# Adding a bias to X on GpSimd in the prologue instead of in the first node layer

## The chip, the cores and the metric

The kernel runs on one core of a Trainium2 chip. What is compared is device time in microseconds (us), as the median of several runs. PE is TensorE (matmuls and transposes), DVE is VectorE, ACT is ScalarE, POOL is GpSimd, and SP is SyncE, which here only issues transfers.

## The reference

Four graph layers over one graph of 1250 nodes (512 features) and 21250 edges. The change concerns the first one, where the bias `b4` is added to the node product and the sum to `x`:

```python
edge_feat = concatenate([x[src], x[dst], edge_attr], axis=-1)
h = mish(edge_feat @ W1 + b1)
messages = mish(h @ W2 + b2)
agg = segment_sum(messages, dst)
u = mish(concatenate([x, agg], axis=-1) @ W3 + b3)
y = x + (u @ W4 + b4)
L0 = layernorm(y) * gamma + beta
x = layernorm(x + L0)          # then layers L1, L2, L3 on x
```

`b4` has 512 elements. The node rows are padded to 1280 and lie in ten row tiles of 128x512.

## The kernel before, in words

One program, one instruction stream for each engine, written by hand; the engines meet only at semaphores. Nothing is scheduled by a planner: each engine runs its stream in the order in which the code is written, and each transfer queue starts its transfers in the order of issue.

**Prologue** (`prepare`, the first 97 us). The ten tiles of `x` are read into `X`, and PE turns each (L500). For each tile PE forms three products: P = x W1a (stored to `p_dram`), Q = x W1b + b1 (to `q_dram`), and for the last six tiles x W3a + b3 (to `z0_dram`). A product is 12 matmuls (hi and lo parts of both operands, L508), into one of two buffers `ps_o`. ACT evacuates P (L477); DVE evacuates Q with `b1` added (L421) and the last six with `b3` added (L434). The evacuations go to four slots `o_sb`, and SP stores each slot (L282, `store`), so a slot is free again only when the store four places earlier has landed (`slot_free`). PE may start Q product r only when evacuation r-2 is done. Between the Q evacuations DVE also forms the lo part of W2 and of the edge weight (L425, L428), each a subtraction of two SBUF tiles.

SP issues, on its one queue: x, the indices, W3, then P store 0 to 9 with loads of `b1`, W2, and the edge weight between them; after P store 7 it loads `b2` (L307) and `b3` (L308); then come the Q stores, the stores of xT and those of the last six tiles. POOL sets a few constants and then waits for all P stores. It gathers rows of `p_dram` for edge blocks 0 and 1 (eight indirect transfers, L230), waits for all Q stores, and gathers rows of `q_dram` on top of them. PE's first edge block starts when the first four of these have landed.

**Edge phase** (to about 849 us): 42 blocks of 512 edges.

**First node layer** (`first_layer`, to about 1005 us). SP loads `b4`, broadcast to 128 partitions (L1222). POOL adds it to the ten tiles of `X` (L1369, semaphore `xb_ready`); between the fifth and sixth it issues the load of W1l of the next layer (L1372). It then computes `bet - b4` (L1374) when the vectors have landed, and after that u = Z*TH (`u_of`, L1361) and `X + (bet - b4)` (`with_beta`, L1365), ten of each. DVE splits the weights (L1393), takes the lo parts of turned tiles (L1397), reduces the counts (L1430), adds the node products (L1441) and later `y_in = ps_y + X` (L1492), for which it waited for `xb_ready`.

In the code: x tile r of `X` is `X[:, cols(r)]`, and `h1` is a buffer of the edge phase whose slices serve as index scratch in the prologue.

Of the kernel before, what the change touches and what calls it, by code (L numbers as in the profile page):

```python
# [9 lines left out]
ALU = mybir.AluOpType  # L10
# [4 lines left out]
D = 512  # L15
KD = D // P
E = 21250
ED = 64
R = -(-N // P)
# [97 lines left out]
def cols(r, n=D):  # L117
    return bass.ds(r * n, n)


def gnn(nc, x, src, dst, eaT, w0a, w0b, w0c, b01, w02, b02, w03, b03, w04, b04, g0, be0,
# [7 lines left out]
    with top:  # L129
# [52 lines left out]
        with ExitStack() as edges:  # L182

            wc_hi, wc_lo = sb("wc_hi", [P, D], F32R, edges), sb("wc_lo", [P, D], F32R, edges)
            b2 = sb("b2", [P, D], F32, edges)
            ea_raw = sb("ea_raw", [P, 2, BE], F32, edges)

            ea_parts, ea_low = sb("ea_parts", [P, BE], F32R, edges), sb("ea_low", [P, BE], F32R, edges)
            oh_src = sb("oh_src", [P, 2, TE, NC], F16, edges)
            agg_sb = sb("agg_sb", [P, 2, D], F32, edges)  # L190
            relT = sb("relT", [P, TE, NB], F32, edges)
            srcT = sb("srcT", [P, TE, NB], F32, edges)
            qT = sb("qT", [P, TE, NB], F32, edges)
            idx_all = sb("idx_all", [P, NB * 2 * TE], I32, edges)
            base_f = sb("base_f", [1, NB], F32, edges)
            base_i = sb("base_i", [1, NB], I32, edges)
            npass = sb("npass", [1, 1], I32, edges)
            iota_src = sb("iota_src", [P, NC], F16, edges)
            x2 = sb("x2", [P, 2, TE * D], F32, edges)
            w3_hi, w3_lo = sb("w3_hi", [P, KD, D], F32R, edges), sb("w3_lo", [P, KD, D], F32R, edges)  # L200
            ea_in = [edge_sem(f"edge_ea_in{i}") for i in range(2)]
            prep_sems = []

            def prep_sem(name):
                prep_sems.append(sem(name, edges))
                return prep_sems[-1]
            prepare_programs, prepared = prepare(nc, sb, pb, prep_sem, ident, eps_col, half_pi, relT, srcT, qT, idx_all, base_f, base_i, npass, iota_src,
                    X, w_raw, agg_sb[:, 0, :], h1, wA_hi, wA_lo, w3_hi, w3_lo, wc_hi, wc_lo, b2, b3, x, src, dst, w0a, w0b, w0c, b01, w02, b02, w03, b03,
                    p_dram, q_dram, z0_dram, xT_dram, agg_dram, adj_dram, zero_out, zero_agg, p_in, q_in, eaT, ea_raw, ea_in, x2)
            edge_programs = edge_phase(nc, sb, pb, sem, edge_sem, prep_sems, prepare_programs, prepared, ident, half_pi, relT, srcT, qT, idx_all, base_f, base_i, npass, iota_src,  # L210
                       h1, Y, w_raw, b3, wA_hi, wA_lo, w3_hi, w3_lo, wc_hi, wc_lo, b2, agg_sb, p_dram, q_dram, agg_dram, adj_dram, eaT, xT_dram,
                       w03, w04, w3b_in, w4_in, zero_out, zero_agg, p_in, q_in, ea_raw, ea_in, x2, z0_dram, z_in, ea_parts, ea_low, oh_src, adj_summed, agg_summed)
# [24 lines left out]


def prepare(nc, sb, pb, prep_sem, ident, eps_col, half_pi, relT, srcT, qT, idx_all, base_f, base_i, npass, iota_src,
            X, w_raw, zeros, h1, w2_hi, w2_lo, w3_hi, w3_lo, wc_hi, wc_lo, b2, b3, x, src, dst, w0a, w0b, w0c, b01, w02, b02, w03, b03,  # L240
            p_dram, q_dram, z0_dram, xT_dram, agg_dram, adj_dram, zero_out, zero_agg, p_in, q_in, eaT, ea_raw, ea_in, x2):


# [3 lines left out]
    with ExitStack() as ctx:  # L247
# [6 lines left out]
        w_hi, w_lo = sb("w_hi", [P, 2 * KD, D], F32R, ctx), sb("w_lo", [P, 2 * KD, D], F32R, ctx)  # L254
        b1 = sb("b1", [P, D], F32, ctx)
        xT_hi, xT_lo = sb("xT_hi", [P, R, D], F32R, ctx), sb("xT_lo", [P, R, D], F32R, ctx)
        o_sb = x2[:, 1, :].rearrange("p (u d) -> p u d", u=OUTS)
        ps_idx, ps_row = pb("ps_idx", [P, 3, TE, NB], ctx), pb("ps_row", [P, 2, 64], ctx)
        ps_t = [pb(f"ps_t{i}", [P, D], ctx) for i in range(2)]
        ps_o = [pb(f"ps_o{i}", [P, D], ctx) for i in range(2)]  # L260
        (z_ready, iota_ready, pass_known, ident_ready, b_in, b2_in, b3_in, idx_in, pad_set, dve, w_hi_ready, w_lo_ready, idx_tr, idx_ready, t_ready, hi_ready,
         lo_ready, m_out, p_evac, q_evac, z_evac, w2_in, w2_split, w2_low, w3_in, w3_split, w3_low, xT_out, turn) = [
            prep_sem("prep_" + n) for n in (
                "z_ready", "iota_ready", "pass_known", "ident_ready", "b_in", "b2_in", "b3_in", "idx_in", "pad_set", "dve", "w_hi_ready", "w_lo_ready", "idx_tr",
                "idx_ready", "t_ready", "hi_ready", "lo_ready", "m_out", "p_evac", "q_evac", "z_evac", "w2_in", "w2_split",
                "w2_low", "w3_in", "w3_split", "w3_low", "xT_out", "turn")]
        w_in = [prep_sem(f"prep_w_in{k}") for k in range(KD + 1)]
        x_in = [prep_sem(f"prep_x_in{r}") for r in range(R)]
        st_out = [prep_sem(f"prep_st_out{u}") for u in range(OUTS)]
# [7 lines left out]
        def prepare_sync(sp):  # L277
# [19 lines left out]
            for r in range(R):  # L297
                sp.wait_ge(p_evac, r + 1)
                store(p_dram, r, r, st_out[r % OUTS])
                if r == 3:  # L300
                    sp.dma_start(b1[:, :], bcast(b01)).then_inc(b_in, 16)
                if r == 5:
                    sp.dma_start(w2_raw[:, :, :], by_slices(w02)).then_inc(w2_in, 16)
                    for half in range(2):
                        sp.dma_start(wc_raw[half * ED:(half + 1) * ED, :], w0c).then_inc(w2_in, 16)
                if r == 7:
                    sp.dma_start(b2[:, :], bcast(b02)).then_inc(b2_in, 16)  # L307
                    sp.dma_start(b3[:, :], bcast(b03)).then_inc(b3_in, 16)  # L308
            for r in range(R):
# [12 lines left out]
        def prepare_gpsimd(pool):  # L322
# [10 lines left out]
            g.memset(zeros, 0.0).then_inc(z_ready, 1)  # L333
            g.iota(iota_src[:, :], pattern=[[1, NC]], base=0, channel_multiplier=0, allow_small_or_imprecise_dtypes=True).then_inc(iota_ready, 1)

            for m in range(R):
                wait(st_out[m % OUTS], 16 * (m // OUTS + 1))
            wait(w_lo_ready, 2 * KD)
# [201 lines left out]
                    pe.wait_ge(z_evac, i - 1)  # L540
                product(2 * R + i, r, w3_hi, w3_lo, 0, w3_low if i == 0 else None)

        return (prepare_sync, prepare_gpsimd, prepare_vector, prepare_scalar, prepare_tensor), (b2_in, xT_out, iota_ready, pass_known, st_out)


def edge_phase(nc, sb, pb, sem, edge_sem, sems_to_clear, prepare_programs, prepared, ident, half_pi, relT, srcT, qT, idx_all, base_f, base_i, npass, iota_src,
# [11 lines left out]
    with ExitStack() as ctx:  # L558
# [38 lines left out]

        raw = [w_raw[:, i * KD:(i + 1) * KD, :] for i in range(2)]
        prepare_sync, prepare_gpsimd, prepare_vector, prepare_scalar, prepare_tensor = prepare_programs
        b2_in, xT_out, iota_ready, pass_known, st_out = prepared  # L600

        def parts_stored(eng):

# [134 lines left out]
        def edges_vector(dve_):  # L738
# [2 lines left out]
            dve_.wait_ge(xT_out, 32)  # L741
            dve_.wait_ge(iota_ready, 1)
            dve_.wait_ge(b2_in, 16)
            v = nc.vector

            def split_edge_attr(b):
# [172 lines left out]
        def edges_scalar(act):  # L919
            prepare_scalar(act)  # L920
            act.wait_ge(xT_out, 32)
            a = nc.scalar

            def evac_adj(b):
# [216 lines left out]
def bcast(vec):  # L1141

    return vec.rearrange("(a d) -> a d", a=1).to_broadcast([P, D])


def by_slices(w):

    return w.rearrange("(k p) d -> p k d", p=P)


def first_layer(nc, sb, pb, sem, edge_programs, edge_sums, sems_to_clear, ident, half_pi, eps_col, X, U_hi, U_lo, Z, w_raw, w_hi, w_lo, b3, b4, gam, bet, deg, rdeg, nrdeg, has, slow,
# [5 lines left out]
    with ExitStack() as ctx:  # L1157
# [26 lines left out]
            "st_ready", "mv_ready", "sd_ready", "rs_ready"))  # L1184
        row_in, a_in = [sem(f"n0_row_in{r}") for r in range(R)], [sem(f"n0_a_in{u}") for u in range(SLOTS)]
        (wl_in, wr_in, b4_in, w3_hi, w3_lo, w4_hi, w4_lo, wl_hi, wl_lo, wr_hi, wr_lo, T_ready, hi_ready, lo_ready, z_out, z_ready, sig, atan, t_ready, aT_ready, aT_evac, d_ready,
         c_dve, deg_tr, b_diff, us_ready, xb_ready, xe_ready, u_T, u_hi, u_lo, y_ready, y_used, sc_ready, res_ready, co_ready, x_new,
         n_T, n_hi, n_lo, n_out, n_used, n_kept, own_out, own_used, edges_done, turn) = [
            sem("n0_" + n) for n in (
                "wl_in", "wr_in", "b4_in", "w3_hi", "w3_lo", "w4_hi", "w4_lo", "wl_hi", "wl_lo",  # L1190
                "wr_hi", "wr_lo", "T_ready", "hi_ready", "lo_ready",
                "z_out", "z_ready", "sig", "atan", "t_ready", "aT_ready", "aT_evac", "d_ready", "c_dve", "deg_tr", "b_diff",
                "us_ready", "xb_ready", "xe_ready", "u_T", "u_hi", "u_lo", "y_ready", "y_used", "sc_ready", "res_ready",
                "co_ready", "x_new", "n_T", "n_hi", "n_lo", "n_out", "n_used", "n_kept", "own_out", "own_used", "edges_done", "turn")]
        edges_sync, edges_late_loads, edges_gpsimd, edges_vector, edges_scalar, edges_tensor, zx_ready, x2_evac = edge_programs
        adj_summed, agg_summed = edge_sums
# [9 lines left out]
        with nc.Block() as block:  # L1206
# [145 lines left out]
            def _(pool):  # L1352
# [3 lines left out]
                def wait(s, v):  # L1356
                    pool.wait_ge(s, v)
                    pool.sem_inc(turn, 1)
# [4 lines left out]
                def with_beta(r):  # L1363
                    wait(us_ready, r + 1)
                    g.tensor_tensor(Z[r][:, :], X[:, cols(r)], bet[:, :], ALU.add).then_inc(xe_ready, 1)  # L1365

                wait(b4_in, 16)
                for r in range(R):
                    g.tensor_tensor(X[:, cols(r)], X[:, cols(r)], b4[:, :], ALU.add).then_inc(xb_ready, 1)  # L1369
                    if r == KD:  # L1370
                        wait(w3_lo, KD)
                        g.dma_start(raw[1], by_slices(w1l)).then_inc(wl_in, 16)  # L1372
                wait(vec_in, 48)
                g.tensor_tensor(bet[:, :], bet[:, :], b4[:, :], ALU.subtract).then_inc(b_diff, 1)  # L1374
                wait(xb_ready, R)
                wait(b_diff, 1)
                for i, (r0, r1) in enumerate(zip(SINES, SINES[1:])):
                    wait(t_ready, i + 1)
# [7 lines left out]
            def _(dve_):  # L1386
# [71 lines left out]
                for s in range(R + LAG + 1):  # L1458
# [27 lines left out]
                        u_low(s + 1)  # L1486
                    if s < R:
                        dve_.wait_ge(y_ready, s + 1)
                        dve_.wait_ge(xb_ready, s + 1)
                        if s >= 1:  # L1490
                            dve_.wait_ge(sc_ready, s)
                        v.tensor_tensor(y_in, ps_y[:, :], X[:, cols(s)], ALU.add).then_inc(y_used, 1)  # L1492
# [616 lines left out]
```

## Time and profile before

| | us |
|---|---|
| median of 3 runs | 1299.02 |
| lowest, highest | 1296.65, 1301.79 |
| span of the profiled execution (the only time recorded for it) | 1300.4 |
| PE busy | 1235.7 |
| prologue: last PE product ends, first edge block starts | 96.2, 97.23 |
| POOL's ten adds of `b4` in the first node layer | 855.64 to 868.87 |

The profile is of one execution. Busy times are shares of its span; in the timelines the first number of a row is a start, the second a duration, both in us, and a bracket gives how long the engine had been idle and what ended that. The chain that ended last reaches back only through the later layers; for the prologue and the first node layer the waits and timelines have to be read.

### The profile page before, as it was taken

The page shows a single profiled execution, that of the slowest core. Times are in us where ns is not written, and L with a number is a line of the kernel's source. Part 1 is how long each engine was busy: PE and PEld are TensorE (multiplying, and loading weights), DVE is VectorE, ACT ScalarE, POOL GpSimd, SP SyncE. Part 2 cuts the span into 40 slices and gives each one's busy share as a digit, 9 for nine tenths or more (in the row PEclk, how much of TensorE's full clock was granted, in tenths as well). Part 3 has the DMA queues.
Part 4 walks back from the last instruction along what each step waited for, and adds up shares of the span by engine and source line. Part 5 has one row for each costly group of instructions (what it writes and reads, how often), then busy time and mean ns, then how long its engine had stood idle before and what let it go on. Part 6 is the DMA issues. An engine that isn't in the chain of part 4 may idle for free. (4 is left out here: it accounts for less than half of the span.)

```text
span 1300.4 us, 19267 instructions
## 1 busy us (share of the span) xinstructions
PE 1235.7 (95%) x6012; PEld 981.3 (75%) x6012; DVE 1018.8 (78%) x1799; ACT 852.0 (66%) x772; POOL 668.0 (51%) x482
## 2 busy tenths in 40 slices
PE   6997999999999999999999999988799987999998
PEld 5775777777777777777777777767587776888886
DVE  3426899999999999999999999876776258757444
ACT  2307999999999999999999999848432102312210
POOL 0057778787788778888888888244400000111000
PEclk8998999999999999999999999989899997999999
DMA  9998877877877788776777887796100620000001
GB/s 291 326 327 179 160 150 160 164 150 145 148 157 156 151 161 163 151 146 139 157 155 156 163 153 145 189 356 263 61 1 1 224 66 1 17 2 2 1 26 56
DMA packets 107195, 182.54 MB, mean 140 GB/s; under 512 B 34994, under 2 KB 44512, under 8 KB 106872
## 3 DMA queue, kind: packets, MB, share of 16 engines
q0 software_dynamic: 70704, 105.14, 42.2%
q1 hardware_dynamic: 29336, 64.35, 14.5%
q10 hardware_dynamic: 7088, 12.20, 2.9%
q8 instruction: 37, 0.61, 0.2%
q14 instruction: 30, 0.25, 0.1%
HBM read 140.68 MB, written 40.78 MB: 140 GB/s over the span
## 5 line engine op out<-in xcount | busy, mean ns | idle before, releaser
L230 POOL DMA_INDIRECT w_raw<-q_dram,idx_all x172 | 336.8, 1958 | 61.5 <-issue 48.0
L1082 PE MATMUL ps_x<-wA_hi,hT_hi 128*128 128x512 f32 x668 | 275.0, 412 | 1.3 <-DVE hT_lo L769 1.3
L1082 PE MATMUL ps_x<-wA_hi,hT_lo 128*128 128x512 f32 x668 | 263.8, 395 | 0.0
L1082 PE MATMUL ps_x<-wA_lo,hT_hi 128*128 128x512 f32 x668 | 263.7, 395 | 0.0
L230 POOL DMA_INDIRECT w_raw<-p_dram,idx_all x176 | 180.0, 1023 | 120.3 <-DMA q_dram<-x 61.8
L1082 PEld LDWEIGHTS ps_x<-wA_hi,hT_hi 128*128 128x128 f32 x668 | 125.3, 188 | 46.8 <-issue 16.4
L1082 PEld LDWEIGHTS ps_x<-wA_hi,hT_lo 128*128 128x128 f32 x668 | 125.2, 187 | 30.7
L1082 PEld LDWEIGHTS ps_x<-wA_lo,hT_hi 128*128 128x128 f32 x668 | 125.3, 188 | 26.6
L778 DVE TENSOR_TENSOR x<-ps_x,b 128x512 f32<-128x512 f32 x167 | 113.8, 682 | 26.1 <-PE ps_x L1082 26.1
L1770 POOL TENSOR_TENSOR tmp_n<-X,gam 128x512 f32<-128x512 f32 x10 | 13.9, 1394 | 228.4 <-DVE t_be L1855 183.6
L762 DVE TENSOR_TENSOR h<-ps_x,h 128x1024 f32<-128x1024 f32 x84 | 98.2, 1207 | 4.1 <-ACT h L948 4.1
L803 DVE TENSOR_TENSOR m_lo<-m,m_hi 128x1024 fp32r<-128x1024 f32 x82 | 99.1, 1208 | 0.0
L769 DVE TENSOR_TENSOR hT_lo<-h,hT_hi 128x1024 fp32r<-128x1024 f32 x84 | 98.8, 1217 | 0.0
L787 DVE TENSOR_TENSOR m<-x,m 128x1024 f32<-128x1024 f32 x82 | 96.4, 1217 | 0.0
L948 ACT ACTIVATE h<-h,half_pi 128x1024 f32<-128x1024 f32 x84 | 92.1, 1144 | 0.5
L1040 PE MATMUL ps_x<-ident,w_raw 128*128 128x128 f32 x672 | 82.0, 276 | 8.7 <-DVE h L762 7.6
L1040 PEld LDWEIGHTS ps_x<-ident,w_raw 128*128 128x128 f32 x672 | 77.2, 142 | 15.0 <-DVE h L762 8.1
L937 ACT ACTIVATE h<-ps_x 128x2048 f32<-128x2048 f32 x42 | 78.4, 1868 | 13.0 <-PE ps_x L1046 13.0
L954 ACT CAST hT_hi<-h 128x1024 fp32r<-128x1024 f32 x84 | 83.4, 1038 | 1.0 <-DVE h L762 0.9
L2004 PE MATMUL ps_sum<-U_hi,adjT_rest 128*128 128x512 f32 x210 | 82.7, 394 | 0.4 <-issue 0.4
L2004 PE MATMUL ps_sum<-U_lo,adjT_rest 128*128 128x512 f32 x210 | 81.9, 390 | 0.0
L971 ACT ACTIVATE m<-m,half_pi 128x2048 f32<-128x2048 f32 x41 | 81.7, 1993 | 0.0
(270 smaller groups left out, 2797.2 us busy)
## 6 DMA issues: line engine op xcount, KB each, us to landing
ea_raw<-in_eaT SPq DMA_DIRECT2D x88, 128.0 KB, 4.7
adj_dram<-adj_sb POOLq DMA_DIRECT2D x42, 210.2 KB, 9.6
adj_dram<-agg_sb ACTq DMA_DIRECT2D x11, 640.5 KB, 13.2
U_lo<-adj_dram SPq DMA_DIRECT2D x10, 640.0 KB, 9.5
adjT_dram<-adjT_sb SPq DMA_DIRECT2D x10, 640.0 KB, 9.8
adjT_rest<-adjT_dram SPq DMA_DIRECT2D x7, 640.0 KB, 9.6
w_raw_g<-in_w SPq DMA_DIRECT2D x4, 1024.0 KB, 7.8
agg_dram<-agg_sb POOLq DMA_DIRECT2D x42, 84.0 KB, 3.7
```

What stands on the lines that cost most here:

```text
L230: g.indirect_dma_start(G[:, slot, c * D:(c + 1) * D], None, rows, bass.IndirectOffsetOnAxis(ap=idx_all[:, i:i + 1], axis=0), **op).then_in ...
L762: v.tensor_tensor(h1[:, b.slot, c], ps_x1[:, c], h1[:, b.slot, c], ALU.mult).then_inc(h1_ready, 1)
L769: v.tensor_tensor(hT_lo[:, b.slot, c], h1[:, b.slot, c], hT_hi[:, b.slot, c].bitcast(F32), ALU.subtract).then_inc(lo_ready, 1)
L778: v.tensor_tensor(x2[:, b.slot, cols(c)], ps_x2[c % 2][:, :], b2[:, :], ALU.add).then_inc(x2_evac, 1 if c + 1 < b.tiles() else TE - c)
L787: v.tensor_tensor(m2[:, b.slot, c], x2[:, b.slot, c], m2[:, b.slot, c], ALU.mult).then_inc(m2_ready, 1)
L803: v.tensor_tensor(m_lo[:, c], m2[:, b.slot, c], m_hi[:, c].bitcast(F32), ALU.subtract).then_inc(mlo_ready, 1)
L948: a.activation(h1[:, b.slot, c], h1[:, b.slot, c], ACT.Sin, scale=-2.0, bias=half_pi[:, :]).then_inc(t1_ready, 1)
L954: a.copy(hT_hi[:, b.slot, c], h1[:, b.slot, c]).then_inc(hi_ready, 1)
L971: a.activation(m2[:, b.slot, :], m2[:, b.slot, :], ACT.Sin, scale=-2.0, bias=half_pi[:, :]).then_inc(t2_ready, 1)
L1040: t.matmul(ps_x1[:, f * BE + c * P:f * BE + (c + 1) * P], G[:, b.slot, c * D + f * P:c * D + (f + 1) * P], ident[:, :], start=(c == 0), st ...
L1082: last = t.matmul(ps_x2[c % 2][:, :], h[:, b.slot, e], w[:, k, :], start=(k == 0 and i == 0), stop=(k == KD - 1 and i == 2))
L2004: last = t.matmul(ps_m[n % 2][:, :], adj_tile(r, k).bitcast(dt), u[:, cols(k)].bitcast(dt), start=(k == 0 and i == 0), stop=(k == R - 1 an ...
```

## The change

`b4` is read by SP in the prologue, into a slice of `h1`, after P store 7 and ahead of `b2` and `b3`. POOL adds it to all ten tiles of `X` as soon as it is there and PE has turned the last tile, before its first gather. DVE and ACT wait for these ten adds at the start of the edge phase, since `h1` is then written. In the first node layer the ten adds and the wait of DVE for them are gone, and POOL issues the load of W1l first. The second read of `b4` stays, for `bet - b4`.

```diff
@@ prepare
+        b4 = h1[:, 0, 0:D]
@@ prepare_sync
                 if r == 7:
+                    sp.wait_ge(idx_tr, 2)
+                    sp.dma_start(b4, bcast(b04)).then_inc(b4_in, 16)
                     sp.dma_start(b2[:, :], bcast(b02)).then_inc(b2_in, 16)
                     sp.dma_start(b3[:, :], bcast(b03)).then_inc(b3_in, 16)
@@ prepare_gpsimd
+            wait(t_ready, R)
+            wait(b4_in, 16)
+            for r in range(R):
+                g.tensor_tensor(X[:, cols(r)], X[:, cols(r)], b4, ALU.add).then_inc(x_plus, 1)
             for m in range(R):
                 wait(st_out[m % OUTS], 16 * (m // OUTS + 1))
@@ edges_vector
             dve_.wait_ge(b2_in, 16)
+            dve_.wait_ge(x_plus, R)
@@ edges_scalar
             act.wait_ge(xT_out, 32)
+            act.wait_ge(x_plus, R)
@@ first_layer, gpsimd
+                wait(w3_lo, KD)
+                g.dma_start(raw[1], by_slices(w1l)).then_inc(wl_in, 16)
                 wait(b4_in, 16)
-                for r in range(R):
-                    g.tensor_tensor(X[:, cols(r)], X[:, cols(r)], b4[:, :], ALU.add).then_inc(xb_ready, 1)
-                    if r == KD:
-                        wait(w3_lo, KD)
-                        g.dma_start(raw[1], by_slices(w1l)).then_inc(wl_in, 16)
                 wait(vec_in, 48)
                 g.tensor_tensor(bet[:, :], bet[:, :], b4[:, :], ALU.subtract).then_inc(b_diff, 1)
-                wait(xb_ready, R)
@@ first_layer, vector
                         dve_.wait_ge(y_ready, s + 1)
-                        dve_.wait_ge(xb_ready, s + 1)
```

POOL's stream in the prologue before, from the constants to the first gathers of `q_dram` (`agg_sb` is the tile of zeros):

```order
L333 MEMSET agg_sb 128x512
L334 IOTA iota_src 128x427
L230 DMA w_raw<-p_dram,idx_all 128x512 [waits prep_st_out0,prep_st_out1,prep_st_out2,prep_st_out3,prep_w_lo_ready,prep_w3_low,prep_idx_ready]
L230 DMA w_raw<-p_dram,idx_all 128x512 x7
L230 DMA w_raw<-q_dram,idx_all 128x512 [waits prep_st_out2,prep_st_out3,prep_st_out0,prep_st_out1,edge_p_in00]
```

The same place now (`h` is the slice of `h1` that holds `b4`):

```order
L336 MEMSET agg_sb 128x512
L337 IOTA iota_src 128x427
L342 TENSOR_TENSOR X<-X,h 128x512 [waits prep_t_ready,prep_b4_in]
L342 TENSOR_TENSOR X<-X,h 128x512 x9
L230 DMA w_raw<-p_dram,idx_all 128x512 [waits prep_st_out0,prep_st_out1,prep_st_out2,prep_st_out3,prep_w_lo_ready,prep_w3_low,prep_idx_ready]
L230 DMA w_raw<-p_dram,idx_all 128x512 x7
L230 DMA w_raw<-q_dram,idx_all 128x512 [waits prep_st_out2,prep_st_out3,prep_st_out0,prep_st_out1,edge_p_in00]
```

Ten adds now stand ahead of the eight gathers of P, nine of them without any wait between. POOL's stream at the start of the first node layer before (`in_w1l` is the weight of the next layer, the first row is the end of the edge phase):

```order
L592 COMPARE_AND_BRANCH
L1369 TENSOR_TENSOR X<-X,b 128x512 [waits n0_b4_in]
L1369 TENSOR_TENSOR X<-X,b 128x512 x4
L1372 DMA w_raw<-in_w1l 128x4x512 [waits n0_w3_lo]
L1369 TENSOR_TENSOR X<-X,b 128x512 x5
L1374 TENSOR_TENSOR bet<-bet,b 128x512 [waits vec_in]
```

And now:

```order
L599 COMPARE_AND_BRANCH
L1377 DMA w_raw<-in_w1l 128x4x512 [waits n0_w3_lo]
L1380 TENSOR_TENSOR bet<-bet,b 128x512 [waits n0_b4_in,vec_in]
L1370 TENSOR_TENSOR TH<-Y,TH 128x512 [waits prep_x_in8,n0_t_ready]
L1370 TENSOR_TENSOR TH<-Y,TH 128x512
```

The ten adds are gone from here, and the load of W1l has moved up by five of them.

## Rows read from the trace of the kernel before

**Rows 1.** The page: busy time, share of the span and instructions of each engine.

```profile
PE 1235.7 (95%) x6012; PEld 981.3 (75%) x6012; DVE 1018.8 (78%) x1799; ACT 852.0 (66%) x772; POOL 668.0 (51%) x482
```

**Rows 2.** Windows: stretch, length, busy PE, PEld, DVE, ACT, POOL, granted clock, DMA, GB/s.

```profile
65.00:70.00 5.00, 5.00 (x24) 4.13 (x23) 2.58 (x4) 0.00 (x0) 3.78 (x5) 1.00 0.94 324
...
90.00:95.00 5.00, 5.00 (x23) 4.04 (x22) 1.39 (x2) 1.28 (x1) 4.36 (x3) 1.00 1.09 234
```

**Rows 3.** Timeline of PE in the prologue: start, duration, operation, idle before and releaser.

```profile
62.73 0.50 PE L508 MATMUL ps_o<-w_hi,xT_hi 128*128 128x512 f32 x1 [0.28 <-DVE x L421]
...
97.23 1.97 PE L1040 MATMUL ps_x<-ident,w_raw 128*128 128x128 f32 x16 [1.04 <-DMA w_raw<-q_dram,idx_all]
```

**Rows 4.** Timeline of DVE in the prologue, the third to fifth evacuation of Q.

```profile
61.99 0.69 DVE L421 TENSOR_TENSOR x<-ps_o,b 128x512 f32<-128x512 f32 x1 [3.58 <-DMA p_dram<-x]
62.60 0.68 DVE L425 TENSOR_TENSOR wA_lo<-x,wA_hi 128x512 fp32r<-128x512 f32 x1
63.20 0.68 DVE L421 TENSOR_TENSOR x<-ps_o,b 128x512 f32<-128x512 f32 x1
...
65.90 0.69 DVE L421 TENSOR_TENSOR x<-ps_o,b 128x512 f32<-128x512 f32 x1 [1.42 <-PE ps_o L508]
```

**Rows 5.** Timeline of POOL in the prologue: first and last P gather, first Q gather.

```profile
64.01 1.55 POOL L230 DMA_INDIRECT w_raw<-p_dram,idx_all  x1 [61.46 <-DMA q_dram<-x]
...
73.54 0.96 POOL L230 DMA_INDIRECT w_raw<-p_dram,idx_all  x1 [0.30 <-issue]
84.11 1.61 POOL L230 DMA_INDIRECT w_raw<-q_dram,idx_all  x1 [9.61 <-DMA q_dram<-x]
```

**Rows 6.** Timeline of SP's queue: loads of b2 and b3, and P stores 8 and 9.

```profile
46.72 0.51 SPq L307 DMA_DIRECT2D b<-in_b  x1
47.27 0.48 SPq L308 DMA_DIRECT2D b<-in_b  x1
49.56 3.05 SPq L282 DMA_DIRECT2D p_dram<-x  x2
```

**Rows 7.** Transfers issued at 46.72, 47.27, 49.56, 80.21 and 74.5 to 80: KB each, us to landing.

```profile
b<-in_b SPq DMA_DIRECT2D x1, 256.0 KB, 11.8
...
b<-in_b SPq DMA_DIRECT2D x1, 256.0 KB, 12.8
...
p_dram<-x SPq DMA_DIRECT2D x1, 256.0 KB, 12.4
...
q_dram<-x SPq DMA_DIRECT2D x1, 256.0 KB, 3.0
...
q_dram<-x SPq DMA_DIRECT2D x2, 256.0 KB, 5.1
```

**Rows 8.** Timeline of POOL at the start of the first node layer.

```profile
855.64 6.18 POOL L1369 TENSOR_TENSOR X<-X,b 128x512 f32<-128x512 f32 x5 [5.77 <-DMA b<-in_b]
861.76 0.85 POOL L1372 DMA_DIRECT2D w_raw<-in_w1l  x1
862.63 6.24 POOL L1369 TENSOR_TENSOR X<-X,b 128x512 f32<-128x512 f32 x5
```

**Rows 9.** Timeline of DVE beside rows 8.

```profile
862.45 6.98 DVE L1393 TENSOR_TENSOR wB_lo<-w_raw,wB_hi 128x512 fp32r<-128x512 f32 x1
```

**Rows 10.** Timeline of POOL and DVE at two later POOL operations with no wait ahead of them.

```profile
902.07 1.83 POOL L1361 TENSOR_TENSOR TH<-Y,TH 128x512 f32<-128x512 f32 x1
...
929.75 1.74 POOL L1361 TENSOR_TENSOR TH<-Y,TH 128x512 f32<-128x512 f32 x1
...
929.46 0.88 DVE L1484 SCALAR_TENSOR_TENSOR adjT_sb<-adjT_sb,n_rs,Y 128x512 f32<-128x512 f32 x1
```

**Rows 11.** Timeline of PE after rows 9: its only wait from 861 to 890.

```profile
874.07 1.28 PE L1561 MATMUL n_ps_adj<-ident,U_lo 128*128 128x128 f32 x10 [0.29 <-ACT adjT_sb L1295]
```

**Rows 12.** Timeline of PE after an idle stretch in the prologue; windows at 20.

```profile
20.29 1.12 PE L500 MATMUL ps_t<-ident,X 128*128 128x128 f32 x4 [4.83 <-DMA X<-in_x]
...
20.00:24.00 4.00, 3.71 (x11) 3.14 (x12) 2.59 (x5) 0.59 (x1) 0.00 (x0) 0.50 1.03 336
```

## What the change will do to the time

> **What bounds the kernel now.** I read the page first: PE is busy 95% of the span [rows 1], so a change pays or costs where PE waits, or where it makes PE wait. The four places that the change touches are the prologue's queues, POOL's stream there, the start of the edge phase, and the start of the first node layer. For each I then read the windows and the timelines.
>
> In the prologue two resources are full at once. From 65 us PE works all of the time at full granted clock, and the 16 DMA engines are also at 0.94 to 1.09 of their time [rows 2]. PE's small wait at 62.73 is the first thing to see: it waited for DVE's third evacuation of Q [rows 3], and that one had waited 3.58 us for P store 8 to land and free its slot [rows 4]. So the landing of P store 8, at 49.56 + 12.4 = 62.0 [rows 6, 7], sets when PE may go on. From there PE never waits until 97.23, where it waits 1.04 us for the gathered rows of Q [rows 3]. These gathers start at 84.11, when the last Q store has landed [rows 5]: issued at 80.2, it took 3.0 us [rows 7], and POOL resumed within a microsecond. A delay of P store 8, or of the last Q store, or of the gathers thus reaches the first edge block one for one, and the edge phase behind it is a steady loop that gives nothing back.
>
> POOL itself has room: its P gathers run from 64.01 to 74.5, and then it waits 9.61 us for the Q stores [rows 5].
>
> **What is removed from the first node layer.** Ten adds, 6.18 + 6.24 = 12.4 us of POOL [rows 8]. Nobody waits for them: the first reader of the sum comes at about 909, forty microseconds later. What they do cost is on DVE. A weight split there, normally 0.68 us, lasted 6.98 us from 862.45 to 869.43, and ended 0.56 us after the second run of five adds did, at 868.87 [rows 8, 9]. DVE was shut out for the whole run. The split has two operands in SBUF; the operations with one operand in PSUM ran at their usual 0.69 beside POOL. But this lock-out of 6.3 us hardly reached PE: between 861 and 890 PE's only wait is 0.29 us, for an ACT copy that had been held up behind DVE [rows 11]. I credit 0.3 us. The bounds are 0 and, if every microsecond of the lock-out came back, 6.3.
>
> The load of W1l is issued up to 6.1 us earlier (855.6 in place of 861.76 [rows 8]). It is a megabyte on a full DMA system and shares it with the first rows of the sums and counts, whose readers have a few microseconds of room. I put it at 0, between -0.3 and +0.5. Also at 0 are the removed wait of DVE for the adds, long satisfied, and the new waits of DVE and ACT for them: the adds end by 74 (below), and ACT, which asks first, does so at about 90. If POOL were 16 us later, these waits would count.
>
> **The load of `b4` in the prologue.** SP has been waiting for ACT's evacuation from 47.8 to 49.56, so the half microsecond that one more issue takes there [rows 6] is hidden, and its wait for the index transposes is long satisfied. But the transfer goes ahead of `b2`, `b3`, and P stores 8 and 9 on the same full queue. `b2` landed at 46.72 + 11.8 = 58.5 and `b3` at 47.27 + 12.8 = 60.1 [rows 6, 7], 1.6 us apart. So one more transfer of 256 KB moves P store 8 by about 1.5 us. PE was already waiting at that point, so all of it counts: **+1.5 us**, between 0 (if the queue has slack I don't see) and 1.6. `b4` itself lands at about 58.5, in the place of `b2`.
>
> **The ten adds in the prologue.** POOL started its adds 0.2 us after `b4` in the first layer landed, so here at 58.7. Ten take 12.4 us [rows 8], to 71.1; if DVE gets in between four times, at 0.5 us each, to 73.1. Then the eight P gathers, 10.5 us [rows 5], to about 83.9. The Q gathers could not have started before 84.11 + 1.5 in any case, so POOL keeps some 2 us of its cover and the adds cost POOL nothing. Without that cover each microsecond would count fully.
>
> What does change is where the P gathers lie. They moved from 64 to 74 into 73 to 84, in front of the last Q stores. While P gathers were still in flight, between 74.5 and 80, Q stores took 5.1 us to land; the last one, after they had landed, took 3.0 [rows 7]. I take the difference: **+2.1 us**, between 0 and 4 (an estimate of the upper end: a doubling of that difference).
>
> **DVE beside the adds.** In 58.7 to 73 DVE has splits with two SBUF operands, the first at 62.60, and right behind it the fourth evacuation at 63.20 [rows 4], which PE needs by 62.73 + 2.7 = 65.4. How long does POOL keep DVE out? The trace has two answers. At 929.46 DVE asked in the middle of one POOL operation while the next one, without a wait between, was queued. It got in at the boundary: its operation took 0.88 us in place of 0.75, and POOL's second one took 1.74 in place of 1.28 [rows 10]. The same shows at 902.07, where POOL's operation took 1.83 [rows 10], and once more at 935. Against these stands the run of five [rows 8, 9], with just the form that the change adds. What is special there is that DVE asked at 862.45, in the middle of POOL's issue of a transfer (861.76 to 862.61). In the prologue no such issue precedes the adds, and DVE asks in mid-run. So I take the hand-over at each boundary: a split waits at most 1.28 us, the evacuation behind it ends at 63.2 + 1.5 + 1.3 + 0.7 = 66.7, and PE, itself 1.5 us later, needs it by 66.9. **0 us**; the other answer is the first rival.
>
> The Trainium skill, "SBUF — State Buffer", section "Who interferes with whom", says that a DVE operation with two SBUF inputs contends with a GpSimd operation that reads SBUF, and that whoever issues first has the shared port for the whole instruction while the other blocks until it is done. By that rule, as a lock of one instruction, the split waits at most 1.28 us here and the sum stays as it is. Rows 10 agree with it; rows 9, with 6.98 us over five instructions, do not. If those rows hold here the sum is the first rival's.
>
> **Sum:** +1.5 + 2.1 + 0 - 0.3 = **+3.3 us**. The sum is made on an execution with a span of 1300.4, 1.4 above the median and well within the 5 us over which the runs spread, so I add it to the median: 1299.0 + 3.3 = **1302.3**. Its own range, with the bounds above, is 1298.5 to 1305.
>
> **Rivals.**
> *The lock-out moves into the prologue (slower).* The ten adds act as one run, as in rows 9. The split asks at 62.60 + 1.5 = 64.1, is shut out until 71.1 and ends at 71.7; the fourth evacuation ends at 72.3. PE needed it at 65.45 and so loses 6.9 us. After 4.83 us without work PE came back at a granted clock of 0.50, the lower level of 1.2 GHz, for the next window of 4 us, busy 3.71 of it [rows 12]; half of that, 1.9, is lost again. P gathers and Q stores both shift, so the +2.1 drops out, and the +1.5 is inside the wait. 6.9 + 1.9 - 0.3 = +8.5: 1307.5. For it speaks the only run of this form in the trace; against it, three hand-overs. It decides from a run that is still going when PE needs the evacuation, that is, past 65.4.
> *The transfers are hidden.* Queue and DMA give way, as the other queues yield; then only the 0.3 is left: 1299 to 1299.5. Against it speaks that PE was already waiting for this very queue.
> *The lock-out had cost more than PE's wait shows (faster).* All 6.3 us come back, and only the +1.5 is paid: 1294.2. Against it speaks rows 11, since PE did not wait.
>
> **Chances.** Forecast 0.47; lock-out in the prologue 0.30; hidden 0.17; gain 0.06. The range that should hold the time 8 times in 10 leaves out the gain and the ends: 1298.0 to 1308.3. A measurement of this kernel can tell about 0.5% from no change, 6.5 us, so the bounds are 1292.5 and 1305.5. Faster: only the far end of the gain, 0.02. Slower: nearly all of the lock-out and the upper end of the forecast, 0.32. Same: 0.66.
>
> **What would show it.** In the profile of the changed kernel: P store 8 lands at 63.4 to 63.6 and PE waits about 1.8 us, not 0.28, for the third evacuation. The adds start at 58.7, and the next splits of DVE last 0.7 to 2 us; one of 7 us or more, ending half a microsecond after the last add, with PE idle from 67 to 72 and its clock at the lower level behind, is the first rival. The last Q store takes about 5 us. The first edge block starts at 100 to 101 us, or at 106. In the first node layer the 6.98 us are gone and the layer is shorter by under a microsecond. I would be wrong if `b4` landed much later than 59, past 62, since POOL's cover of 2 us then ends, or if the edge phase itself changed length.

## The result, and the profile after it

The changed kernel took 1303.67 us (median of 6 runs, 1302.29 to 1306.44), the kernel before 1298.24 beside it (6 runs): a ratio of 1.0043, with an interval from 1.0030 to 1.0056. It is slower by 5.4 us. The profiled execution took 1303.6, its span is 1301.9. Three of all executions below (1396 and 1551 us of one kernel, 4534 us of the kernel before) were far slower than the rest of their kernel, and the ratios leave them out.

The spans of the two traces differ by 1.5 us only, which is less than the change costs, so the loss has to be looked for stage by stage. The first place is POOL's timeline in the prologue; against it stand [rows 5].

```profile
55.54 14.90 POOL L342 TENSOR_TENSOR X<-X,h 128x512 f32<-128x512 f32 x10 [52.99 <-DMA h<-in_b]
70.62 1.22 POOL L230 DMA_INDIRECT w_raw<-p_dram,idx_all  x1 [0.18 <-DMA q_dram<-x]
...
79.72 0.96 POOL L230 DMA_INDIRECT w_raw<-p_dram,idx_all  x1 [0.30 <-issue]
85.57 1.61 POOL L230 DMA_INDIRECT w_raw<-q_dram,idx_all  x1 [4.90 <-DMA q_dram<-x]
```

`b4` landed and the ten adds ran in one group of 14.90 us; the P gathers, which had started at 64.01, start at 70.62. POOL still waits 4.90 us for the Q stores, so neither the adds nor the P gathers as work for POOL delay the first Q gather. Its releaser is the last Q store. That store was issued by SP at 78.34; among the transfers issued from 78.1 to 78.7 (KB each, us to landing) it stands so, to be held against the 3.0 of [rows 7]:

```profile
q_dram<-x SPq DMA_DIRECT2D x1, 256.0 KB, 6.4
```

What is new beside it are the P gathers: the last two of them were issued after it. In that window their queue (packets, MB, share of the 16 engines) had half of the engines' time:

```profile
q0 software_dynamic: 31, 0.11, 50.4%
```

Over the whole flight of the store, 78.34 to 84.80, this queue had 38.1% of the engines' time, 2.5 us; over the flight of the last Q store before, 80.20 to 83.30, it moved nothing. The two 1 MB stores of xT that are issued right behind the last Q store are there in both kernels. The windows (columns as in [rows 2]) show the other side of their move:

```profile
65.00:70.00 5.00, 5.00 (x24) 4.14 (x23) 3.06 (x4) 0.00 (x0) 5.00 (x4) 1.00 0.73 277
70.00:75.00 5.00, 5.00 (x24) 4.14 (x23) 0.94 (x3) 0.00 (x0) 3.90 (x5) 1.00 0.73 225
...
95.00:100.00 5.00, 0.00 (x0) 0.00 (x0) 2.83 (x10) 0.00 (x0) 4.39 (x3) 0.84 1.10 250
100.00:105.00 5.00, 5.00 (x22) 4.43 (x24) 0.00 (x0) 0.00 (x0) 0.19 (x1) 0.50 0.87 180
```

From 65 to 75 the DMA engines are busy 0.73 of the time. Before they were at 0.94 in the first half [rows 2] and, in the second half, at the 1.00 of this row of the kernel before:

```profile
70.00:75.00 5.00, 5.00 (x24) 4.14 (x23) 1.38 (x2) 0.00 (x0) 3.58 (x4) 1.00 1.00 346
```

That is (0.94 + 1.00 - 0.73 - 0.73) x 5 = 2.4 us of all 16 engines left unused, about what the gathers then took beside the last Q store. PE's timeline shows where it arrives: PE's last product of the prologue, the first and the third edge block, and the start of the first node layer, in the kernel after.

```profile
93.92 0.40 PE L515 MATMUL ps_o<-w_hi,xT_lo 128*128 128x512 f32 x1
...
100.00 3.68 PE L1049 MATMUL ps_x<-ident,w_raw 128*128 128x128 f32 x16 [5.69 <-DMA w_raw<-q_dram,idx_all]
...
131.59 1.91 PE L1049 MATMUL ps_x<-ident,w_raw 128*128 128x128 f32 x16
...
854.61 1.31 PE L1565 MATMUL n_ps_adj<-ident,U_lo 128*128 128x128 f32 x10 [0.94 <-SPq L1230]
```

The third block and the node layer of the kernel before:

```profile
126.47 1.91 PE L1040 MATMUL ps_x<-ident,w_raw 128*128 128x128 f32 x16
...
849.33 1.31 PE L1561 MATMUL n_ps_adj<-ident,U_lo 128*128 128x128 f32 x10 [0.94 <-SPq L1221]
```

Read these in pairs. PE waits 5.69 us before the first block in place of 1.04 [rows 3]; its last product of the prologue had ended at 94.3 (before: 96.2). Its first transposes then take 3.68 us in place of 1.97, at the granted clock of 0.50 that the window at 100 shows, the lower level of 1.2 GHz. Of the 4.65 us more that PE waited, 3.4 are the last Q store's; 1.3 come after it, since from the first Q gather to the first block it took 13.1 us before (84.11 to 97.23) and 14.4 after (85.57 to 100.00). From the third block (126.47, 131.59) to the node layer (849.33, 854.61) it is 722.9 us before and 723.0 after: the edge phase passes every microsecond on. The prologue itself ended 1.9 us earlier in this trace, which lies within the scatter: over the twelve traces that are compared in this document its last product ends anywhere from 93.5 to 97.9. The measure that hardly depends on it is **the distance from PE's last product to the third block**: 30.3 us before, 37.3 after.

Beside the earlier prologue, the rest of the program hides part of these 7.0 us in the span: from the node layer's start to the end it is 451.1 us before and 447.3 after. That is not shown to be a gain of the change. In the six traces without the ten adds in the node layer this part takes 446.6 to 450.7 us (448.3 in the mean), in the six with them 447.2 to 451.1 (449.4). It goes more with the clock at which the node layer's first product runs: in the trace before, the first matmul of it takes 0.76 us at a granted clock of 0.50, after 0.47 at 1.00. In the five traces with 0.47 this part is 446.6 to 447.8 us long, in the others 447.5 to 451.1.

DVE in the prologue, beside the adds (against [rows 4]):

```profile
56.47 0.92 DVE L432 TENSOR_TENSOR wA_lo<-x,wA_hi 128x512 fp32r<-128x512 f32 x1
59.48 0.69 DVE L428 TENSOR_TENSOR x<-ps_o,b 128x512 f32<-128x512 f32 x1 [2.10 <-DMA p_dram<-x]
60.09 1.48 DVE L432 TENSOR_TENSOR wA_lo<-x,wA_hi 128x512 fp32r<-128x512 f32 x1
...
62.10 1.18 DVE L432 TENSOR_TENSOR wA_lo<-x,wA_hi 128x512 fp32r<-128x512 f32 x1
...
64.63 1.60 DVE L432 TENSOR_TENSOR wA_lo<-x,wA_hi 128x512 fp32r<-128x512 f32 x1
...
67.35 0.68 DVE L435 TENSOR_TENSOR wc_lo<-h,wc_hi 128x512 fp32r<-128x512 f32 x1
```

All five operations with two SBUF operands got in within the run of ten adds: four after 0.24 to 0.92 us more than their usual 0.68, the fifth at no cost. Together DVE lost 2.46 us, and the ten adds took 14.90 in place of 12.42, 2.48 more. That the two are so equal is not a rule (2.80 and 2.38 in the trace of the adds alone, below), but both engines pay, and PE did not wait for any of it.

### The profile page after: what moved, and what is told of

It reads as the page before. It is cut to its first block and busy times, and to the rows that moved or that the text cites. A ratio compares the mean times of both kernels' runs of the same rounds, so it can differ in the third digit from the quotient of the medians.

```text
span 1301.9 us, 19271 instructions
## 1 busy us (share of the span) xinstructions
PE 1236.6 (95%) x6012; PEld 983.0 (76%) x6012; DVE 1016.4 (78%) x1799; ACT 851.8 (65%) x772; POOL 696.4 (53%) x482
## 5 line engine op out<-in xcount | busy, mean ns | idle before, releaser
L230 POOL DMA_INDIRECT w_raw<-q_dram,idx_all x172 | 359.6, 2091 | 56.8 <-issue 47.1
## 6 DMA issues: line engine op xcount, KB each, us to landing
adjT_dram<-adjT_sb SPq DMA_DIRECT2D x10, 640.0 KB, 12.4
```

The lines of the kernel that those rows point to most:

```text
L230: g.indirect_dma_start(G[:, slot, c * D:(c + 1) * D], None, rows, bass.IndirectOffsetOnAxis(ap=idx_all[:, i:i + 1], axis=0), **op).then_in ...
```

## The experiments

Each ratio is to runs of the kernel before on the same chip; "third block" is the distance defined above. Only the edits that matter are shown.

### The read alone

```diff
                 if r == 7:
+                    sp.wait_ge(idx_tr, 2)
+                    sp.dma_start(b4, bcast(b04)).then_inc(b4_in, 16)
```

> The kernel before, with the second read of b4 in the prologue (after P store 7) and nothing else; the sum in the node layer is as before, and DVE and ACT wait for the read at the start of the edge phase. Queue theory (the read pushes P store 8 and PE waits for that slot): +1.5 us, ratio 1.001, and PE waits 1.5 to 1.8 us for the third evacuation of Q. Placement theory (what costs is that the P gathers are pushed behind the adds): 0, ratio 1.000.

1300.02 us, ratio 1.0000 (0.9987 to 1.0013), while the medians differ by 1.6 us (before: 1298.46). By the time alone the +1.5 us of the queue theory can't be ruled out. The timelines rule out its mechanism. DVE's third evacuation of Q started at 60.60, not later than the 61.99 of [rows 4], PE waited for nothing between 55 and 95, and the prologue is no longer: in the four traces with the read behind P store 7 PE's last product ends at 93.8 to 97.0, in the six without any read at 93.5 to 96.2. DVE's timeline, there and in the node layer, where the lock-out came again behind the issue of W1l:

```profile
60.60 0.69 DVE L424 TENSOR_TENSOR x<-ps_o,b 128x512 f32<-128x512 f32 x1 [2.40 <-DMA p_dram<-x]
...
862.67 7.12 DVE L1398 TENSOR_TENSOR wB_lo<-w_raw,wB_hi 128x512 fp32r<-128x512 f32 x1
```

### The node layer alone

```diff
+                wait(w3_lo, KD)
+                g.dma_start(raw[1], by_slices(w1l)).then_inc(wl_in, 16)
                 wait(b4_in, 16)
-                for r in range(R):
-                    g.tensor_tensor(X[:, cols(r)], X[:, cols(r)], b4[:, :], ALU.add).then_inc(xb_ready, 1)
```

This kernel leaves `b4` out of the first layer's sum.

> The prologue is that of the kernel before; in the first node layer the ten adds are gone and the load of W1l is issued first, so the bias b4 is left out of the first layer's sum. My prediction priced this half at -0.3 us, ratio 0.9998. The trace after says it may be more, since PE's first product of the layer took 2.85 us there and 4.54 before: then -1 to -3 us, ratio 0.998 to 0.999, with the 6.98 us of DVE at 0.68.

1298.39 us, ratio 0.9998 (0.9986 to 1.0011). The gain of 1 to 3 us that the trace after had suggested did not come. The split takes 0.68 us again, and the time doesn't change within some 1.8 us: the 6.3 us of lock-out had been off the path, or nearly.

```profile
859.66 0.68 DVE L1389 TENSOR_TENSOR wB_lo<-w_raw,wB_hi 128x512 fp32r<-128x512 f32 x1
```

### The ten adds alone

Zeros are added to X at the place of the change, without a read of `b4`; the node layer keeps its own adds.

```diff
+            wait(t_ready, R)
+            wait(b2_in, 16)
+            for r in range(R):
+                g.tensor_tensor(X[:, cols(r)], X[:, cols(r)], zeros, ALU.add).then_inc(x_plus, 1)
             for m in range(R):
```

> The kernel before, with ten extra adds on POOL in the prologue (the tile of zeros is added to X) that wait for the read of b2, which lands where b4's would; no read of b4 there, and the node layer keeps its adds. Placement theory: the P gathers start at 70 to 73 and the loss is that of the whole change plus what the node layer gave back, +5 to +7 us, ratio 1.004 to 1.0055. Queue theory: 0 from this half. Port theory (DVE is kept out by the adds and PE waits for an evacuation): a wait of PE for DVE between 60 and 75 us, of 1 us or more.

1303.58 us, ratio 1.0034 (1.0021 to 1.0047), below the 1.004 expected but reaching it with its interval. Its timeline of POOL, then of PE and of DVE in the node layer:

```profile
55.09 14.80 POOL L339 TENSOR_TENSOR X<-X,agg_sb 128x512 f32<-128x512 f32 x10 [52.54 <-DMA b<-in_b]
70.07 1.21 POOL L230 DMA_INDIRECT w_raw<-p_dram,idx_all  x1 [0.17 <-issue]
...
84.87 1.61 POOL L230 DMA_INDIRECT w_raw<-q_dram,idx_all  x1 [4.74 <-DMA q_dram<-x]
...
98.21 3.54 PE L1046 MATMUL ps_x<-ident,w_raw 128*128 128x128 f32 x16 [3.70 <-DMA w_raw<-q_dram,idx_all]
...
863.89 7.41 DVE L1399 TENSOR_TENSOR wB_lo<-w_raw,wB_hi 128x512 fp32r<-128x512 f32 x1
```

This is the picture of the change, with the same gathers, the same store (5.5 us to land) and the slow first transposes. The adds alone bring most of the loss, if not all.

### The P gathers late, without any add

```diff
+            wait(q_evac, 6)
             for m in range(R):
```

POOL waits for the sixth Q evacuation in place of adding anything. In the kernel before that evacuation ends at 69.3, so the gathers start near the 70.62 of the change; the 72 expected was too late a guess.

> The kernel before, with no adds and no read in the prologue: POOL only waits for the sixth evacuation of Q before its first P gather, so the gathers start at about 72 instead of 64. Placement theory: as in the run with the adds, +4 to +6 us, ratio 1.003 to 1.005, last Q store landing 6 to 7 us after issue instead of 3. Port theory: 0, since nothing meets DVE at the port.

1302.44 us, ratio 1.0026 (1.0013 to 1.0038). Its trace is of the execution of 1396 us, so it isn't set beside the others. A plain wait costs 3.4 us: a late start of the gathers costs time by itself, without an add and without any contention between POOL and DVE. That is less than the 4 to 6 us expected and than the 5.4 of the change. The intervals overlap, so these runs don't tell whether the remaining 2 us are real.

### The adds split around the P gathers

Of the changed kernel: three adds before the P gathers, seven behind them.

```diff
-            for r in range(R):
+            for r in range(3):
                 g.tensor_tensor(X[:, cols(r)], X[:, cols(r)], b4, ALU.add).then_inc(x_plus, 1)
...
+            for r in range(3, R):
+                g.tensor_tensor(X[:, cols(r)], X[:, cols(r)], b4, ALU.add).then_inc(x_plus, 1)
             for m in range(R, 2 * R):
```

> The changed kernel, but only three of the ten adds stand ahead of POOL's P gathers in the prologue and seven behind them, where POOL waits for the last Q store. Placement theory: the P gathers start at 63 to 65 again, the DMA engines are busy from 65 to 75, the last Q store lands about 3 us after issue, and the loss is gone: -1 to +1.5 us against the kernel before, ratio 0.999 to 1.001. Adds theory (what costs is POOL's or DVE's time in the prologue, wherever the adds stand): +3 to +5 us, ratio 1.003 to 1.004.

1299.68 us, ratio 1.0000 (0.9991 to 1.0009). Same work, same read, the loss is gone: the adds and the read cost nothing that can be measured when the gathers start early. POOL's timeline, then the first edge block in PE's:

```profile
58.54 4.25 POOL L342 TENSOR_TENSOR X<-X,h 128x512 f32<-128x512 f32 x3 [55.99 <-DMA h<-in_b]
65.36 1.22 POOL L230 DMA_INDIRECT w_raw<-p_dram,idx_all  x1 [2.58 <-issue]
...
75.44 8.77 POOL L352 TENSOR_TENSOR X<-X,h 128x512 f32<-128x512 f32 x7
84.62 1.61 POOL L230 DMA_INDIRECT w_raw<-q_dram,idx_all  x1 [0.41 <-issue]
...
98.25 1.97 PE L1051 MATMUL ps_x<-ident,w_raw 128*128 128x128 f32 x16 [1.25 <-DMA w_raw<-q_dram,idx_all]
```

The seven adds fill POOL's old wait (9.61 us in [rows 5], 0.41 now) almost exactly, and the last Q store landed in 2.7 us.

### What makes the lock-out of [rows 9]

Two orders of the same work in the first node layer; the first issues W1l ahead of all ten adds, the second behind them.

```diff
+                wait(w3_lo, KD)
+                g.dma_start(raw[1], by_slices(w1l)).then_inc(wl_in, 16)
                 wait(b4_in, 16)
                 for r in range(R):
                     g.tensor_tensor(X[:, cols(r)], X[:, cols(r)], b4[:, :], ALU.add).then_inc(xb_ready, 1)
-                    if r == KD:
-                        wait(w3_lo, KD)
-                        g.dma_start(raw[1], by_slices(w1l)).then_inc(wl_in, 16)
```

> The kernel before; in the first node layer POOL issues the load of W1l ahead of all ten adds of b4 instead of between the fifth and sixth. Time: 0 within 1.5 us. Run theory (a run of adds without waits keeps DVE out until it ends): DVE's weight split, asking at about 862, lasts until the tenth add is done, 5 us or more. Issue theory (only a request of DVE that falls into POOL's issue of a transfer is shut out): the split waits for one add, 0.7 to 2 us.

> The kernel before; in the first node layer POOL does all ten adds and then issues the load of W1l. Time: 0 within 1.5 us. Run theory: DVE's weight split at about 862 lasts until the tenth add is done, at 868. Issue theory: 0.7 to 2 us, as in the prologue of the changed kernel, where ten adds let DVE in four times.

With W1l first: 1300.76 us, ratio 1.0008 (0.9999 to 1.0018). Timelines of POOL and DVE:

```profile
854.00 0.86 POOL L1368 DMA_DIRECT2D w_raw<-in_w1l  x1 [5.73 <-DMA b<-in_b]
854.88 12.41 POOL L1371 TENSOR_TENSOR X<-X,b 128x512 f32<-128x512 f32 x10
...
860.12 7.72 DVE L1392 TENSOR_TENSOR wB_lo<-w_raw,wB_hi 128x512 fp32r<-128x512 f32 x1
```

With W1l last: 1299.08 us, ratio 0.9989 (0.9979 to 0.9998):

```profile
857.42 12.85 POOL L1369 TENSOR_TENSOR X<-X,b 128x512 f32<-128x512 f32 x10 [5.79 <-DMA b<-in_b]
870.21 0.85 POOL L1371 DMA_DIRECT2D w_raw<-in_w1l  x1
...
864.27 1.12 DVE L1392 TENSOR_TENSOR wB_lo<-w_raw,wB_hi 128x512 fp32r<-128x512 f32 x1
```

Behind the issue, DVE asked five microseconds into the run of adds and was still shut out until 0.5 us after its last one (867.29, and 867.84 for the split). Without an issue ahead, DVE asked at the same kind of place and got in after 0.44 us. So DVE's own moment does not decide, and neither theory fits both runs: a run of adds keeps DVE out to its end when it stands behind POOL's issue of a transfer, and not otherwise. The transfer of W1l itself landed 9.6 us after its issue, by 864.5 at the latest, and DVE was shut out for another three microseconds; so its flight doesn't explain the rest of the lock-out. Between the two kernels there are 1.7 us (1300.76 and 1299.08), at the edge of what their intervals tell apart.

### The read, and with it the adds, earlier

Of the changed kernel: the read of `b4` after P store 4 in place of 7.

```diff
+                if r == 4:
+                    sp.wait_ge(idx_tr, 2)
+                    sp.dma_start(b4, bcast(b04)).then_inc(b4_in, 16)
...
                 if r == 7:
-                    sp.wait_ge(idx_tr, 2)
-                    sp.dma_start(b4, bcast(b04)).then_inc(b4_in, 16)
```

> The changed kernel with the read of b4 after P store 4 instead of after P store 7, so that it lands at about 50 and the ten adds run from 50 to about 64. Placement theory: the P gathers start at 64 to 65, as before the change, and most of the loss is gone, ratio 0.999 to 1.002. Adds theory: the loss stays, ratio 1.003 or more.

1298.71 us, ratio 0.9990 (0.9981 to 0.9999). The adds run from 48.29 to 63.15, and the P gathers start at 64.60, as before. Since the upper end touched 1, the same kernel ran again, beside the changed kernel once more and a kernel with a shorter wait for the gathers (`wait(q_evac, 4)` in the kernel before, no adds, no read). The execution of the change that was traced here took 1299.26 us, the fastest of its six and 5 below their median.

> The kernel with the early read of b4 once more, to see whether it beats the kernel before or only equals it: placement theory alone says the same time, ratio 0.999 to 1.001; a gain clear of 1.000 would mean that the node layer gives something back.

> The changed kernel itself, on the same chip and beside the same runs of the kernel before as the other two: ratio 1.003 to 1.0055, clearly above the run with the early read, from which it differs only in where the read of b4 stands.

> The kernel before, with POOL waiting only for the fourth evacuation of Q before its first P gather, so the gathers start at about 66 to 68 instead of 64. Placement theory, if the cost grows with the delay: a third to a half of what the wait for the sixth cost (ratio 1.0026), so 1.0005 to 1.0015. If there is a point from which it costs (the gathers must be out of the way when the last Q store is issued at about 79): 1.000, since they end at 78.

Early read again: 1299.02 us, ratio 1.0006 (0.9996 to 1.0016), so it equals the kernel before, and its small gain did not come again. The change again: 1304.23 us, ratio 1.0047 (1.0031 to 1.0062). The shorter wait: 1297.95 us, ratio 0.9997 (0.9983 to 1.0011): of the two theories the one with a point from which it costs, though the gathers started at 65.40 and not at 66 to 68, so it is a weak test. It has this timeline of POOL and of PE:

```profile
65.40 1.21 POOL L230 DMA_INDIRECT w_raw<-p_dram,idx_all  x1 [62.85 <-DMA q_dram<-x]
...
83.96 1.61 POOL L230 DMA_INDIRECT w_raw<-q_dram,idx_all  x1 [8.51 <-DMA q_dram<-x]
...
96.54 1.97 PE L1041 MATMUL ps_x<-ident,w_raw 128*128 128x128 f32 x16 [1.02 <-DMA w_raw<-q_dram,idx_all]
```

### The traces side by side

| kernel | P gathers start | last Q store lands in | DMA share 65:70, 70:75 | third block | ratio |
|---|---|---|---|---|---|
| read alone | 63.06 | 2.7 | 1.02, 1.01 | 30.8 | 1.0000 |
| before | 64.01 | 3.0 | 0.94, 1.00 | 30.3 | 1 |
| early read (first trace) | 64.60 | 2.1 | 0.98, 1.01 | 30.3 | 0.9990, 1.0006 |
| adds split | 65.36 | 2.7 | 1.04, 1.02 | 30.9 | 1.0000 |
| shorter wait | 65.40 | 3.5 | 0.89, 1.00 | 30.3 | 0.9997 |
| adds alone | 70.07 | 5.5 | 0.60, 0.71 | 33.9 | 1.0034 |
| the change again | 70.39 | 5.8 | 0.73, 0.76 | 34.2 | 1.0047 |
| the change | 70.62 | 6.4 | 0.73, 0.73 | 37.3 | 1.0043 |

The four traces not in the table (node layer alone, W1l first, W1l last, early read again) have P gathers from 60.9 to 64.1, a last Q store of 2.1 to 3.0 us and a third block at 30.5 to 31.0. Kernels whose P gathers start by 65.4 lose nothing that can be measured, whatever else they do. Those that start them at 70 or later leave 2.2 to 3.2 us more of DMA time unused between 65 and 75 than the kernel before, their last Q store takes 5.5 us or more, and the third block comes 3.6 to 7.0 us later. The 7.0 is the high end: the second trace of the same kernel has 3.9, and the medians of its runs say 5.4 and 5.6. Nor do the three order themselves by the unused time, as the adds alone left most of it and lost least.

## Why the prediction was right, and where its steps were off

The time, 1303.67, lies 1.4 above the 1302.3 predicted and in the forecast's own range; the difference from the kernel before is +5.4 beside +3.3, and it is below the bound of 0.5%, though the interval (1.0030 to 1.0056) is clear of no change. By its steps:

- **The place of the P gathers, +2.1: the right mechanism, sized too low.** It makes up most of the loss, and perhaps all of it: by the ratios 0.0026 x 1298.5 = 3.4 us when only a wait moves them, 4.4 with the adds alone, and the intervals of both reach to that of the change. The landing of the last Q store grew by 3.4 us (3.0 to 6.4), 2.8 in the second trace of the change. The prediction took 5.1 from stores that were issued when the last P gather had been; here the last Q store, at 78.34, was issued before the last two gathers (78.46 and 79.72). And it priced the landing only. The longer wait of PE also cost it its clock: 3.68 in place of 1.97 us for the first transposes, 1.7 more, which the first rival had in its sum and the forecast did not.
- **The read of `b4`, +1.5: wrong in its mechanism.** Alone it measured 0, within 1.7 us either way, which does not by itself exclude 1.5; the timelines do. The step said that P store 8 would land at 63.5 with PE waiting 1.8 us behind it. It landed at 48.30 + 11.2 = 59.5, less time than the 12.4 of [rows 7] though there was one more transfer ahead of it; PE did not wait there in any of the four traces with the read at this place. That `b2` and `b3` landed 1.6 us apart was no price for one more transfer in that queue. The two misses partly cancel: the sum came out near for a reason that is not fully its own.
- **The adds cost POOL nothing: right**, with more room than was thought. They started at 55.5 and not 58.7, since `b4` landed earlier, the P gathers started at 70.6 and not 73.1, and POOL kept 4.90 us of wait ahead of the Q gathers, for 2 predicted.
- **DVE beside the adds, 0: right.** Five operations got in, four of them in 0.92 to 1.60 us. The Trainium skill's rule ("SBUF — State Buffer", "Who interferes with whom"), that the port is held for one instruction, agrees with these and with the 1.12 us of the kernel with W1l last. It does not agree with 6.98, 7.12, 7.41 and 7.72 us, all behind an issue of W1l.
- **Why [rows 9] were special: half right.** The reason given was that DVE asked in the middle of the issue. The run with W1l first refutes that, as DVE asked five microseconds after it. What holds is the condition, an issue by POOL right ahead of the adds, which the prologue doesn't have.
- **The node layer, -0.3: not contradicted.** The ratio of 0.9998 (0.9986 to 1.0011) can't tell -0.3 us from 0, and leaves no room for the 6.3 of the upper bound. That the 6.98 us would not come back was read from PE's missing wait [rows 11], and it held.
- **The first edge block at 100 to 101:** it came at 100.00, but from a prologue that ended 1.9 us earlier than the one before, so this agreement is luck; in the second trace of the change it came at 97.75.

The first rival fell with the hand-overs, the gain with the node layer alone. "The transfers are hidden" holds for the read, which is half of what it said.

What stays open: why a store takes twice as long beside the P gathers (the unused DMA time and the gathers beside the store are shown, the cause inside the queues only argued, and no run has the one without the other), whether the change loses some 2 us beyond the place of the gathers, where between 65.4 and 70 the cost begins, and what in an issue makes POOL's following adds one closed run. Seven adds behind gathers in the kernel with split adds don't answer that, since DVE had no two-SBUF work beside them.

## What to carry to other kernels

Work put on an engine that is idle "for 10 us" is free only at the right end of that idle time: here the ten adds cost 4 to 5 us when they pushed the gathers late and nothing when seven of them stood behind, or when all came earlier. When an engine issues transfers, look at what its work does to the DMA engines' load over time: a gap there, ahead of a stage that needs them fully, moves transfers into that stage, and here the next landing that an engine waited for took twice as long. And a difference of a few microseconds is better read as a distance between two marks on the same engine than from the spans of two traces, which here showed 1.5 us of a loss of 5.4.

## What the runs showed of the hardware

A run of POOL adds right behind POOL's own issue of a 1 MB transfer shut DVE's two-SBUF subtraction out until the run ended, over five adds (6.98, 7.12, 7.41 us) as over ten (7.72 us); the same adds with the issue behind them, or with none, let it in after 0 to 1.1 us, in five kernels. The last 256 KB store of Q landed in 2.1 to 3.5 us when the P gathers had started by 65.4, and in 5.5 to 6.4 when they started 5 us later and the last one or two were issued behind it. One more transfer of 256 KB ahead of a queue's stores, in a stage where the DMA engines are full, had no cost that could be measured, within 1.7 us.
